# Expert weights of a vision block fetched by GpSimd row gathers in place of SyncE broadcast loads

## The diff under test

`spread_weights` moves from SyncE to GpSimd. In place of two loads that each read eight rows with a broadcast over 64 partitions, eight indirect DMAs each gather 128 rows, one per partition, for one expert; the row numbers come from a list in SBUF. There are two lists, for even and odd groups; they come from the host as float32, are made into integers by VectorE, and GpSimd adds 2 to one (`next_rows`) for the group after the next. The first two fetches of SyncE stood ahead of its last two `save_weights` and waited for the saves of the first batch; those of GpSimd wait for the saves of all batches.

```diff
-                def spread_weights(u, p):
-                    sp.wait_ge(w_saved, 16 * SAVES * (1 if isinstance(u, int) and u < BATCH else BATCHES))
-                    for half in range(2):
-                        rows = w_rows[E * half:E * half + E, u, :, :].rearrange("e k n -> e (k n)")
-                        sp.dma_start(wb[p][D * half:D * half + D, :, :],
-                                     rows.unsqueeze(0).to_broadcast([D, E, T])).then_inc(wb_loaded[p], 16)
-
                 def quad(u, p, has_next, has_after_next):
-                    if has_after_next:
-                        sp.wait_ge(weighted_ready, E * u + E)
-                        spread_weights(u + 2, p)
                     sp.wait_ge(sum_ready, E * u + E)
                     sp.dma_start(out[u, :, :], result[p][:, :]).then_inc(out_stored[p], 16)
 
-                sp.wait_ge(tok_done, NQ)
-                spread_weights(0, 0)
-                spread_weights(1, 1)
                 for batch in range(BATCHES - 2, BATCHES):
                     save_weights(batch)
...
+                    nc.vector.tensor_copy(twos[:, :], twos_sb[:, :]).then_inc(lists_made, 1)
+                    for p in range(2):
+                        nc.vector.tensor_copy(row_list[p][:, :], row_now[p][:, :]).then_inc(lists_made, 1)
...
+                def next_rows(u, p):
+                    o = 1 - p
+                    if isinstance(u, int):
+                        pool.wait_ge(wb_loaded[o], FETCHES * ((u + 1) // 2))
+                    else:
+                        pool.wait_ge(wb_loaded[o], FETCHES // 2 * (u + 1 - o))
+                    nc.gpsimd.tensor_tensor(row_list[o][:, :], row_list[o][:, :], twos[:, :], ALU.add)\
+                        .then_inc(row_list_ready[o], 1)
+
+                def spread_weights(u, p):
+                    if isinstance(u, int) and u < 2:
+                        pool.wait_ge(w_saved, 16 * SAVES * BATCHES)
+                    else:
+                        pool.wait_ge(row_list_ready[p], u // 2 if isinstance(u, int) else (u - p) // 2)
+                        next_rows(u, p)
+                    for e in range(E):
+                        nc.gpsimd.indirect_dma_start(
+                            wb[p][:, e, :], None, w_rows.rearrange("r q k n -> (r q) (k n)"),
+                            bass.IndirectOffsetOnAxis(row_list[p][:, e:e + 1], 0)).then_inc(wb_loaded[p], 16)
+
                 def quad(u, p, has_next, has_after_next):
                     if has_after_next:
                         fetch(u + 2, p)
+                        pool.wait_ge(weighted_ready, E * u + E)
+                        spread_weights(u + 2, p)
...
                 weights_by_token(BATCHES - 1)
+                pool.wait_ge(lists_made, 3)
+                spread_weights(0, 0)
+                spread_weights(1, 1)
+                next_rows(1, 1)
                 quads(pool, quad)
```

More of the change, by code:

```diff
@@ L3, with vit_block_program @@
 from contextlib import ExitStack
-def vit_block_program(nc, x, tok_w, columns, wq, wk, w1, b1, wr, br, w2, b2, mats, priority, w_rows, out):
+def vit_block_program(nc, x, tok_w, columns, wq, wk, w1, b1, wr, br, w2, b2, mats, priority, first_rows, w_rows, out):
     f32 = mybir.dt.float32
@@ L68, in vit_block_program @@
         prio = sb("prio", [P, ROWS_BATCH, E])
+        row_now = [sb(f"row_now{p}", [P, E]) for p in range(2)]
+        twos_sb = sb("twos_sb", [P, E])
+        twos = sb("twos", [P, E], mybir.dt.uint32)
+        row_list = [sb(f"row_list{p}", [P, E], mybir.dt.uint32) for p in range(2)]
         eps1 = sb("eps1", [P, 1])
@@ L89, in vit_block_program @@
         setup_mm = sem("setup_mm")
+        lists_made = sem("lists_made")
         def wait(engine, semaphore, count):
@@ L226, in vit_block_program @@
         gelu_ready = sem("gelu_ready")
+        FETCHES = 16 * E
+        row_list_ready = [sem("row_list_ready0"), sem("row_list_ready1")]
         wb_loaded = [sem("wb_loaded0"), sem("wb_loaded1")]
@@ L262, in _ @@
                 load(1, 1)
-                for dst, src in ((prio[:, :, :], priority), (w2_sb[:, :, :], w2), (b2_sb[:, :], b2)):
+                for dst, src in ((prio[:, :, :], priority), (row_now[0][:, :], first_rows[0]),
+                                 (row_now[1][:, :], first_rows[1]), (twos_sb[:, :], first_rows[2]), (w2_sb[:, :, :], w2), (b2_sb[:, :], b2)):
                     sp.dma_start(dst, src).then_inc(expert_weights_loaded, 16)
@@ L515, in _ @@
                 pe.wait_ge(xc2_ready, NQ)
-                pe.wait_ge(expert_weights_loaded, 16 * 3)
+                pe.wait_ge(expert_weights_loaded, 16 * 6)
                 first_layer(0, 0, 0)
@@ L678, in set_up_experts @@
                     done(nc.vector.tensor_scalar(w1_gamma[:, :, :], w1_sb[:, :, :], gamma, None, ALU.mult))
-                    dve.wait_ge(expert_weights_loaded, 16 * 3)
+                    dve.wait_ge(expert_weights_loaded, 16 * 6)
+                    nc.vector.tensor_copy(twos[:, :], twos_sb[:, :]).then_inc(lists_made, 1)
+                    for p in range(2):
+                        nc.vector.tensor_copy(row_list[p][:, :], row_now[p][:, :]).then_inc(lists_made, 1)
                     assert count[0] == SETUP_ALL
@@ L858, in weigh_expert @@
                         if isinstance(u, int):
-                            dve.wait_ge(wb_loaded[p], 32 * (u // 2) + 32)
+                            dve.wait_ge(wb_loaded[p], FETCHES * (u // 2) + FETCHES)
                         else:
-                            dve.wait_ge(wb_loaded[p], 16 * (u - p) + 32)
+                            dve.wait_ge(wb_loaded[p], FETCHES // 2 * (u - p) + FETCHES)
                     dve.wait_ge(y_done, E * u + e + 1)
@@ L995 @@
     arrays["mats"] = np.stack([np.eye(PARTS) - blocks, blocks, np.eye(PARTS)], axis=1)
+    half_rows = np.repeat(np.arange(2) * E, D)[:, None] + np.arange(E)[None, :]
+    arrays["first_rows"] = np.stack([half_rows * NQ, half_rows * NQ + 1, 0 * half_rows + 2])
     arrays["priority"] = np.broadcast_to(np.arange(E, 0, -1), (PARTS, 32, E))
```

## The computation

```python
h = einsum("bnk,ek->bne", patches(x), W) + b          # 196 patches of 16x16x3
h = concatenate([cls_tok, h], axis=1)                  # 197 tokens
h = h + attention(layernorm(h), Wq, Wk)
xn = layernorm(layernorm(h)) * gamma + beta
logits = xn @ Wr + br                                  # 8 experts
w_full = softmax over the two largest logits, 0 elsewhere
for e in range(8):
    y += (gelu(xn @ W1[e] + b1[e]) @ W2[e] + b2[e]) * w_full[..., e, None]
h = h + y
```

## The kernel as it stood

| | before |
|---|---|
| time, median of 2 runs | 860.42 us (857.94 to 862.90) |
| profiled execution, its own time | 862.83 us |
| its span | 861.0 us |
| PE busy | 827.8 us, 96% |
| DVE busy | 630.1 us, 73% |
| ACT busy | 506.0 us, 59% |
| POOL (GpSimd) busy | 136.8 us, 16% |
| mean granted clock of TensorE | 0.965 of full |
| DMA | 137.78 MB, mean 160 GB/s |
| chain that ended last, by engine | PE 94%, DVE 3%, ACT 1%, issue 1%, DMA 1% |

### Its profile

The page is one execution under the profiler, slowest core; times in us unless marked ns, Lnnn a source line. Parts: engine busy times, 40 slices in busy tenths (PEclk is TensorE's granted clock), DMA queues, the critical chain, the costliest instruction groups (busy, mean ns, idle before and its releaser), DMA issues.

```text
span 861.0 us, 16890 instructions
## 1 busy us (share of the span) xinstructions
PE 827.8 (96%) x5014; PEld 403.9 (47%) x5014; DVE 630.1 (73%) x1427; ACT 506.0 (59%) x1162; POOL 136.8 (16%) x188
## 2 busy tenths in 40 slices
PE   5999999999999999999985999999999999999997
PEld 2455555555555555555553333333333333333332
DVE  1477788878878787787864677777777777777776
ACT  1376666666766766666643555555555555555554
POOL 0122222323223232232312000000000000000000
PEclk9899999999999999999955999999999999999999
DMA  9455455364453554544070366777667876777662
GB/s 359 168 211 205 147 211 189 149 230 163 179 222 139 203 207 145 212 178 162 5 152 5 75 146 146 147 169 153 146 142 148 169 150 144 146 150 169 147 145 65
DMA packets 54144, 137.78 MB, mean 160 GB/s; under 512 B 12256, under 2 KB 49504, under 8 KB 50144
## 3 DMA queue, kind: packets, MB, share of 16 engines
q1 hardware_dynamic: 54112, 137.38, 56.8%
HBM read 130.10 MB, written 7.26 MB: 160 GB/s over the span
## 4 chain that ended last, share of the span: by engine, by line
PE 94%; DVE 3%; ACT 1%; issue 1%; DMA 1%; DVEq 0%; SPq 0%; ACTq 0%
PE psum L488 23%; PE psum L496 22%; PE psum L334 16%; PE psum L384 7%; PE psum L372 6%; PE psum L398 6%; PE psum L442 3%; PE psum L467 3%; PE psum L457 2%; PE psum L419 2%; PE psum L409 1%; PE psum L431 1%; PE psum L420 1%; PE psum L432 1%; DMA xt<-x_in 1%
## 5 line engine op out<-in xcount | busy, mean ns | idle before, releaser
L615 ACT ACTIVATE gelu<-psum,b_full 128x788 f32<-128x788 f32 x256 | 220.9, 913 | 163.5 <-PE psum L488 163.5
L864 DVE SCALAR_TENSOR_TENSOR weighted<-psum,b_sb,wb 128x394 f32<-128x394 f32 x256 | 160.7, 628 | 100.4 <-PE psum L496 87.0
L488 PE MATMUL psum<-x,w_gamma 64*128 64x394 f32 x1024 | 207.0, 523 | 5.3 <-ACT gelu L615 5.0
L496 PE MATMUL psum<-gelu,w_sb 128*64 128x394 f32 x1024 | 198.8, 510 | 0.0
L334 PE MATMUL psum<-xt,tok_w_sb 128*64 128x392 f32 x768 | 156.4, 518 | 6.7 <-DMA xt<-x_in 6.7
L488 PEld LDWEIGHTS psum<-x,w_gamma 64*128 64x128 f32 x1024 | 89.2, 188 | 120.5 <-ACT gelu L615 81.5
L880 DVE TENSOR_TENSOR result<-weighted,result 128x394 f32<-128x394 f32 x224 | 125.4, 560 | 0.1
L496 PEld LDWEIGHTS psum<-gelu,w_sb 128*64 128x64 f32 x1024 | 62.4, 136 | 120.7 <-issue 88.1
L541 ACT ACTIVATE probs<-psum,nmax 99x197 f32<-99x197 f32 x256 | 108.3, 430 | 3.2 <-DVE nmax L748 3.2
L748 DVE TENSOR_REDUCE nmax<-psum 99x2 f32<-99x394 f32 x128 | 69.4, 563 | 50.0 <-PE psum L372 50.0
L917 POOL TENSOR_TENSOR probs<-probs,rsums 99x394 f32<-99x394 f32 x64 | 55.7, 871 | 207.7 <-DVE rsums L753 207.7
(11 more groups left out here) (92 smaller groups left out, 809.2 us busy)
## 6 DMA issues: line engine op xcount, KB each, us to landing
xt<-x_in SPq DMA_DIRECT2D x31, 2352.0 KB, 8.8
wb<-w_rows SPq DMA_DIRECT2D x64, 788.0 KB, 9.6
tokens_out<-result SPq DMA_DIRECT2D x32, 197.0 KB, 8.6
xt<-x_in SPq DMA_DIRECT2D x3, 784.0 KB, 6.4
w_rows<-w_turned SPq DMA_DIRECT2D x48, 16.0 KB, 6.3
h_store<-w_in SPq DMA_DIRECT2D x1, 512.0 KB, 6.1
w_sb<-w_in SPq DMA_DIRECT2D x1, 256.0 KB, 10.7
tok_w_sb<-tok_w_in SPq DMA_DIRECT2D x1, 192.0 KB, 2.3
```

The source lines that it names most:

```text
L488: last = nc.tensor.matmul(z1_banks[e % 2][:, half, 0:T], w1_gamma[a:b, e, :], x2[p][a:b, :], start=True, stop=True)
L496: last = nc.tensor.matmul(y_bank[e % 4][D * half:D * half + D, 0:T], w2_sb[:, e, :], gelu[e % 4][:, half, :], start=True, stop=True)
L615: nc.scalar.activation(gelu[e % 4][:, :, :], z1_banks[e % 2][:, :, 0:T], ACT.Gelu, bias=b1_full[:, e:e + 1]).then_inc(gelu_ready, 1)
L864: nc.vector.scalar_tensor_tensor(weighted[e % 2][:, :], y_bank[e % 4][:, 0:T], b2_sb[:, e:e + 1], wb[p][:, e, :], ALU.add, ALU.mult)\
```

## Measured

The kernel now needs 6.2% more time.

The changed kernel takes 914.35 us (median of 2 runs, 913.27 and 915.42) against 860.42 us: 6.25% slower, ratio 1.0625 with a 95% interval of 1.0566 to 1.0684. Its profiled execution took 913.27 us, with a span of 911.5 us against 861.0 us, so 50.5 us are to be found in the trace; it is less than the 53.9 us between the medians because the profiled execution before, 862.83 us, lay above its median.

What follows compares the result with a forecast made beforehand. TensorE was taken to bound the expert stage, at 12 us a group. To the 860.42 us before, +16 us at the border of the stages and 4 us for possibly slow gathers gave 880 us, range 868 to 935.

Steps and rivals of the forecast that it cites:

- it takes about 12.6 us and hides: Expert stage, later groups: at 1.2 us a gather a fetch takes about 12.6 us and costs no time.
- deadline: Expert stage, later groups: a fetch has a group of 12 us plus about 2.5 us.
- 2.5 us of catching up: Expert stage: VectorE can regain about 2.5 us, needing 1.19 us per expert against TensorE's 1.5 us.
- the bound on a gather: Expert stage, later groups: above about 1.45 us a gather, a fetch no longer hides.
- The guessed durations: Fetches on GpSimd: 1.2 us a gather, eight take 9.6 us, the last lands perhaps 2.5 us later.
- The border of the stages: Before the first experts: weights gathered after all saves, VectorE starts near 493 us, TensorE loses about 13 us.
- The lower clock after the stop: First matmuls after TensorE's idle stretch: restart at half clock costs about 3 us more.
- The row that was read for this: Profile of the kernel before: after an idle stretch TensorE restarted at half clock, 3.0 us where 1.6 us is normal.
- The sum: Border of the stages: TensorE's loss of about 13 us and about 3 us of clock make +16 us.
- The tail: Expert stage, later groups: slow gathers, above about 1.45 us each, do not hide; 4 us added for it.
- the upper end: Top of the range, 935 us; at 2 us a gather each of 30 groups loses some 4 us.

## Looking back

### Why the prediction was wrong

The prediction was slower, 880 us in a range of 868 to 935 us; it came out slower, 914.35 us, but the loss was 54 us where 20 us were forecast.

- **Main cause of the outcome: fills that take turns.** Two thirds of the loss came in the expert stage, where the changed kernel has two weight buffers and GpSimd waited for one buffer's gathers to land before it issued those for the other: a fill then takes 13.2 us from start to start (0.35 us list, 9.7 us issues, 3.1 us landing), and a group of experts needs only 12.0 us of TensorE. With the list update alone put behind the gathers the kernel took 879.68 us, 34.7 us less, and the groups went back from 13.04 to 11.94 us.
- **The step that failed: "it takes about 12.6 us and hides".** This was said of the gathers for a later group, with 1.2 us a gather. It gave each fill its own deadline, a group of 12 us plus 2.5 us of catching up, as if fills for the two buffers could overlap. The diff says otherwise: `next_rows` stands ahead of the gathers and waits for the other buffer's landing. With that wait the limit is the 12 us of a group and nothing more, and the bound on a gather is not 1.45 us but, by an estimate, about 1.1 us (12.0 less 0.35 and 3.1 us, plus the last gap of 0.3 us, over eight). Even the guessed 12.6 us lay above 12, and so did the 12.1 us that its own terms add up to (eight times 1.2 us and 2.5 us); where the other 0.5 us came from was not said. The deadline itself was not refuted: where the fills overlap, gathers of 1.25 us cost no time. With the list update behind the gathers TensorE was busy for all of the 340 us from 500 to 840 us.
- **The guessed durations held, by luck.** No row before had priced a gather; it was guessed at 1.2 us and measured 1.25 us from start to start. The wait behind the last one was guessed at 2.5 us and measured 2.7 us at the border of the stages and 3.1 us later, from the end of GpSimd's record. On the end of that record the trace agrees with the Trainium skill, Perfetto Trace Analysis, section "DMA Instruction — SWDGE (GPSIMD)": it marks the last descriptor written, not the data moved, so a fill cannot be read from GpSimd's busy time alone.
- **The border of the stages was right.** The first groups' weights were to come late, because they are gathered only after all saves. VectorE was to start near 493 us and started at 493.07 us; TensorE was to lose 13 us and lost 13.81 us. The lower clock after the stop was to cost 3 us and cost 2.7 us: sixteen matmuls took 5.7 us instead of 3.0 us, at a granted clock of 0.50. The row that was read for this did not show it, though: in the kernel before the granted clock was 0.50 from 430 to 475 us already, ahead of the 5 us stop that was named as the cause. The sum was +16 us; the first output store came 16.1 us later, and with the first two groups loaded early again the profiled span fell by 16.6 us.
- **The tail was put in the wrong place.** The 4 us added for slow gathers stood for a cost above 1.45 us a gather. What happened was no slow gather but 1.1 us lost per group, over 31 groups. That 914.35 us lies inside the range is luck: the upper end stood for gathers of 2 us, whose own price, 4 us in each of 30 groups, would have been 120 us and beyond the range.

### What to carry to other kernels

With two buffers, read for every fill which waits stand ahead of its first issue on the issuing engine, the waits of helpers and of index lists too: with one wait for the other buffer's landing a whole fill, issues and landing, has to fit into the time of one group (13.2 us against 12.0 us here), and without it the landing runs under the issues of the next fill. Bookkeeping for the next fill belongs behind the issues of the present one; here that was worth 34.7 us. A fetch moved to another queue also moves in order: what had been asked for before the last saves now came after them, and with the first two groups loaded early again the profiled span was 16.6 us shorter.

### What the runs showed that was not expected

The gathers seem to have taken less of the DMA engines' time than the broadcast loads, for the same bytes. The queue of SyncE before:

```profile
q1 hardware_dynamic: 54112, 137.38, 56.8%
```

After, the queue of the gathers shows 16,384 packets for 51.66 MB and 22.6% of 16 engines' 911.5 us, 206 us. Before, SyncE's queue took 56.8% of 861.0 us, 489 us, of which 233 us (25.6% of 911.5 us) are left after; so by an estimate the loads took about 256 us, if the rest of that queue took as long before as after. The gathers' packets are 3.15 KB on average, the size of two rows of 1,576 bytes; the loads, by the difference of the two counts, had 33,360 packets, about one row each. Why that is quicker was not tried, and it gained nothing here, since the DMA engines were not the limit (the two queues took 48% of their time after).

A shorter stop of TensorE was also followed by the lower clock: in the changed kernel a wait of 2.33 us at 674 us was followed by eight matmuls in 2.79 us instead of 1.54 us, with a granted clock of 0.68 from 675.6 to 679.2 us and 1.00 again from 681.2 us. After a stop of 0.53 us, which ended at 609.39 us, it was 1.00 (609 to 612 us). From the first store to the last TensorE was idle 24.7 us longer than before and busy 9.6 us longer; how much of the latter is the clock was not separated.
